# Dividing a graph layer's sums bank by bank, and moving part of two row folds and two residual sums on VectorE

## The chip, the cores and the metric

The kernel runs on one core of a Trainium2 chip. The metric is the time of one execution on the device, in microseconds (us), as the median of several runs. The five engines of the core work from queues of their own, each in the order in which the program issues to it; they are kept in step by semaphores.

## The reference, cut to what matters

Eight graphs of 1024 nodes with 128 channels each run through four residual layers: neighbour maximum, two graph attentions, and multi-head attention with 8 heads.

```python
h = jnp.maximum(_layernorm(x, axis=-1), 0.0)
x = x + _L0_gnn_ref(adj, h, ...)   # max over the first 25 neighbours, then a matmul and relu
h = jnp.maximum(_layernorm(x, axis=-1), 0.0)
x = x + _L1_gnn_ref(h, adj, ...)   # softmax(where(adj, relu(s_i + d_j))) @ (h @ W), then elu
h = jnp.maximum(_layernorm(x, axis=-1), 0.0)
x = x + _L2_gnn_ref(h, adj, ...)   # the same with leaky relu, no elu
h = jnp.maximum(_layernorm(x, axis=-1), 0.0)
x = x + _L3_gnn_ref(h, adj, ...)   # 8 heads of softmax(where(adj, q k^T / 4)) v, then Wo
```

## The kernel before

The 1024 nodes of a graph are 8 tiles (`T = 8`) of 128 partitions. A stage (`stages(g, par, a, n)`, written once for each engine) works on three graphs at once: layers 1, 2 and 3 of graph `g` (the two graph attentions and the heads), layer 0 of graph `a = g + 1` (called `beside`), and the neighbour lists of graph `n = g + 2` (called `ahead`). The order of the work on each engine is written out by hand in these `stages`. Graph 0 is "late" by one tile, so its stage calls `beside` pieces with numbers one lower; graph 7 has no `a`, graphs 6 and 7 have no `n`. Below, the two graph attentions are called by their index in the code, `l = 0` and `l = 1`.

**Layer 0 of the next graph.** GpSimd gathers the 25 neighbour rows of a tile into one of two buffers `rows` (tile `t` in buffer `t % 2`). VectorE folds the 25 rows to their maximum in `fold_rows(g, t, part)`: part 0 is line 713, part 1 lines 716 and 718, part 2 lines 721 and 727, of which 727 writes `agg` and raises `rows_used`. `reduce_rows` is all three parts. TensorE then transposes `agg` into bank `ABANK` of PSUM (`agg_T`, line 1683), ScalarE copies it out, TensorE makes the layer's output in the other part of the same bank (`agg_out`, lines 1689 to 1691), and VectorE adds the residual in `finish_rows` (line 737), which raises `abank_dve` by one for each tile. `agg_T(g, t)` waits for `rows_used` of tile `t` and for `abank_dve` of all tiles ahead of `t`:

```python
                pe.wait_ge(rows_used.sem, rows_used.of(g, t + 1))
                if t == 0:
                    pe.wait_ge(abank_act.sem, abank_act.of(g, 2))
                else:
                    pe.wait_ge(abank_dve.sem, abank_dve.of(g, t))
                pe.transpose(ps[:, ABANK, 0:P], agg[:, t % 2, :], ident[:, :]).then_inc(aggT_full.sem, 1)
```

**A graph attention.** On VectorE: `add_max` (line 800 eight times, then a chain of small operations up to line 819, which raises `c_ready`), `add_row` (line 824), `add_logits` (line 836 for each tile, with other work beside it), `add_out` (reciprocals line 849; for `l = 0` lines 857, 862, 866, for `l = 1` line 871), `norm_rows_B` (lines 576 to 600) and `apply_low` (line 778). On TensorE: `trans_x` (1735), `add_rows` (1745), `add_proj` (1754), `add_sources` (1762), `add_colsum` (1771), then, for `l = 1`, `agg_T` of tile 2 (1683), `add_attend` with mask matmuls (1788), `empty_sums` (1805), `agg_out` of tile 2, 24 filler matmuls (`keep_going`, line 1719), `c_rows` (1778), three more fillers, and the loop over 8 tiles (1836, 1838, 1796). The sums of the 8 tiles lie in three banks (`ADD_TILES`: tiles 0 to 2, 3 to 5, 6 and 7); TensorE raises `pv_full` as each bank is complete.

In the stage of graph 0, `agg_T` of the second stretch is not there; instead `listed` waits for `abank_dve` of 2 behind `empty_sums(0)` and ahead of the 24 fillers.

**The heads.** After `l = 1`, TensorE runs `trans_x`, `qkv` (1853, 1855, 1858), `agg_T` of tile 4 (tile 3 in graph 0), 26 fillers, and `first_scores` (1875). VectorE runs a fold, a `finish_rows`, `qkv` (lines 881, 887, 900), `mark_empties`, two pieces of a list, and `head_max` (line 915). The steps of `qkv` on VectorE alternate with copies on ScalarE. The parts of q and k go by DMA, issued by SyncE and ScalarE, into the stacks `stackq` and `stackk` (tile `U` in the trace), which `first_scores` waits for. `add_max` waits for the two matmul pairs of `add_rows` (line 1745) through `d_full`.

The steps of `stages` on TensorE around the change (`late` is 1 in graph 0 only):

```python
                add_colsum(g)
                if not late:
                    beside(agg_T, 2)
                add_attend(g, 1, lambda jt: listed(1, jt))
                ...
                qkv(g)
                beside(agg_T, 4 - late)
                keep_going(OUTB, 26)
                first_scores(g, lambda: beside(empties, g))
```

Of the kernel before, what the change touches and what calls it, by code (L numbers as in the profile page):

```python
# [17 lines left out]
ALU = mybir.AluOpType  # L18
# [3 lines left out]
B, N, C = 8, 1024, 128  # L22
P = 128
# [23 lines left out]
AW = C + 3  # L47
ADD_TILES = ((0, 3), (3, 6), (6, 8))
# [8 lines left out]
PIECES = 2 * ROUNDS + 2  # L57
JW = P // WB
CH_C = 1 + 6
LN_STEPS = 4 + 3 * NEWTON + 1  # L60
PICKED = 4
PICKED_SLOT = {0: 1, 1: 3, 2: 5, 3: 7}
# [26 lines left out]
def not_first(g):  # L89

    return not isinstance(g, int) or g > 0
# [18 lines left out]
def build(nc, x, adj, W0, b0, W1, a1, W2, a2, Wq, bq, Wk, bk, Wv, bv, Wo, bo, out):  # L110
    ctx = ExitStack()
    with ctx:
# [6 lines left out]
        def count(name, per, skip=0):  # L119
            return Count(sem(name), per, skip)  # L120
# [201 lines left out]
        cs_full = count("cs_full", 1)  # L322
        cs_ready = count("cs_ready", 1)
        pv_full = count("pv_full", 2 * len(ADD_TILES))
        ch_y = count("ch_y", 3 + 1)
        ye_ready = count("ye_ready", 1)
        x_taken = count("x_taken", 1)
        x_ready = count("x_ready", 2)
# [184 lines left out]
        def _(dve):  # L513
            V = dve
# [324 lines left out]

            def add_out(g, l):  # L840

                ch = Chain(ch_y, g, 3 * l)
                pvs = []
                for n, (t0, t1) in enumerate(ADD_TILES):
                    dve.wait_ge(pv_full.sem, pv_full.of(g, l * len(ADD_TILES) + n + 1))
                    m = t1 - t0
                    pv = ps[:, OUTB + n, 0:m * AW].rearrange("p (t c) -> p t c", t=m)
                    pvs.append((t0, t1, pv))
                    last = V.reciprocal(rden[:, t0:t1], pv[:, :, AW - 1])
                last.then_inc(ch.sem, 1)  # L850
                dve.wait_ge(ch.sem, ch.next())
                if l == 0:
                    dve.wait_ge(x_taken.sem, x_taken.of(g, 1))
                    if not_first(g):
                        dve.wait_ge(o_stored.sem, o_stored.before(g, 16))
                    for t0, t1, pv in pvs:
                        last = V.tensor_tensor(
                            y[:, t0 * C:t1 * C].rearrange("p (t c) -> p t c", c=C), pv[:, :, 0:C],
                            rden[:, t0:t1].rearrange("p (t a) -> p t a", a=1).broadcast_to([P, t1 - t0, C]), ALU.mult)
                    last.then_inc(ch.sem, 1)  # L860
                    dve.wait_ge(ch.sem, ch.next())
                    V.scalar_tensor_tensor(out=xB[:, :, :], in0=y.rearrange("p (t c) -> p t c", t=T), scalar=0.0,
                                           in1=xB[:, :, :], op0=ALU.max, op1=ALU.add).then_inc(ch.sem, 1)
                    dve.wait_ge(ch.sem, ch.next())
                    dve.wait_ge(ye_ready.sem, ye_ready.of(g, 1))
                    V.scalar_tensor_tensor(out=xB[:, :, :], in0=ye.rearrange("p (t c) -> p t c", t=T), scalar=1.0,
                                           in1=xB[:, :, :], op0=ALU.min, op1=ALU.add).then_inc(x_ready.sem, 1)
                else:
                    for t0, t1, pv in pvs:
                        for t in range(t0, t1):  # L870
                            last = V.scalar_tensor_tensor(out=xB[:, t, :], in0=pv[:, t - t0, 0:C],
                                                          scalar=rden[:, t:t + 1], in1=xB[:, t, :],
                                                          op0=ALU.mult, op1=ALU.add)
                    last.then_inc(x_ready.sem, 1)

            def qkv(g):
# [88 lines left out]
            def stages(g, par, a, n):  # L965

                def beside(what, *args):
                    if a is not None:
                        what(a, *args)

                def ahead(what, *args):
                    if n is not None:
                        what(n, *args)

                late = 1 if is_first(g) else 0

                def beside_first(jt):
                    if jt == 0:
                        empties_nan(g)
                    elif jt == 1:  # L980
                        ahead(stats_A, par)
                    elif jt == 2:
                        beside(lists, 3, 1 - par, ROUNDS + 2, ROUNDS + 4)
                    elif jt == 3:
                        beside(finish_rows, 0, 1 - par)
                        beside(lists, 3, 1 - par, ROUNDS + 4)
                        ahead(scales_A)
                    elif jt == 4:
                        beside(fold_rows, 2 - late, 0)
                    elif jt == 5:  # L990
                        beside(fold_rows, 2 - late, 1)
                    elif jt == 6:
                        ahead(make_key, 0, ABANK)
                    else:
                        beside(fold_rows, 2 - late, 2)

                def beside_second(jt):
                    if jt == 1 and not late:
                        beside(finish_rows, 2, 1 - par)
                    if late and jt in (3, 5, 7):  # L1000
                        beside(fold_rows, 2, (jt - 3) // 2)
                    if jt == 5:
                        ahead(make_key, 2, ABANK)
                    ahead(list_piece, 0, par, jt)

                add_max(g, 0)
                if not_first(g):
                    last_residual(0, y3_full.before(g, 1))
                add_row(g, 0)
                if not_first(g):  # L1010
                    last_residual(1, y3_full.before(g, 2))
                if is_first(g):
                    beside(reduce_rows, 0)
                add_logits(g, 0, beside_first)
                ahead(make_key, 1, ABANK)
                add_out(g, 0)
                norm_rows_B(g, 1)
                apply_low(g, 1)
                if not late:
                    beside(reduce_rows, 3)  # L1020
                beside(finish_rows, 1, 1 - par)
                add_max(g, 1)
                add_row(g, 1)
                add_logits(g, 1, beside_second)
                ahead(lists, 0, par, T)
                ahead(make_key, 3, ABANK)
                add_out(g, 1)
                norm_rows_B(g, 2)
                apply_low(g, 2)
                beside(reduce_rows, 4 - late)  # L1030
                beside(finish_rows, 3 - late, 1 - par)
                qkv(g)
                beside(mark_empties, 1 - par)
                ahead(lists, 1, par, 0, 2)
                head_max(g, 0, lambda: None)
                beside(finish_rows, 4 - late, 1 - par)
                beside(reduce_rows, 5 - late)
                head_max(g, 1, lambda: beside(finish_rows, 5 - late, 1 - par))
                ahead(lists, 1, par, 2, 4)
                ahead(make_key, 4, ABANK)  # L1040
                beside(reduce_rows, 6 - late)
                head_max(g, 2, lambda: beside(finish_rows, 6 - late, 1 - par))
                ahead(make_key, 5, ABANK)
                beside(reduce_rows, 7 - late)
                head_max(g, 3, lambda: beside(finish_rows, 7 - late, 1 - par))
                ahead(make_key, 6, ABANK)
                ahead(lists, 1, par, 4)
                if late:
                    beside(reduce_rows, T - 1)
                    ahead(lists, 2, par)  # L1050
                    ahead(make_key, 7, ABANK)
                    beside(finish_rows, T - 1, 1 - par)
                    beside(norm_rows_B, 0)
                    ahead(lists, 3, par, 0, ROUNDS + 2)
                    normalise(g)
                    ahead(reduce_rows, 0)
                else:
                    ahead(lists, 2, par)
                    ahead(reduce_rows, 0)
                    ahead(make_key, 7, ABANK)  # L1060
                    beside(norm_rows_B, 0)
                    ahead(lists, 3, par, 0, ROUNDS + 2)
                    normalise(g)
                ahead(reduce_rows, 1)
                if a is None:
                    last_residual(0, y3_full.of(g, 1))
                    last_residual(1, y3_full.of(g, 2))
# [93 lines left out]
        def _(act):  # L1161
# [133 lines left out]
                    beside_tile(jt)  # L1295

            def add_elu(g):
                act.wait_ge(ch_y.sem, ch_y.of(g, 2))
                A.activation(ye, y, ACT.Exp).then_inc(ye_ready.sem, 1)

            def qk_evac(g):
# [866 lines left out]
```

## Time and profile before

| | us |
|---|---|
| median of 3 runs | 2523.57 |
| lowest, highest | 2522.46, 2524.78 |
| the profiled execution | 2527.21 |
| its span, first to last instruction | 2525.0 |
| busy: PE, DVE, POOL, ACT | 2245.4, 2012.8, 1497.9, 1265.2 |
| mean granted TensorE clock | 0.966 |

PE is TensorE's matmuls, PEld its weight loads, DVE is VectorE, ACT is ScalarE, POOL is GpSimd. A line such as L737 is a line of the kernel before. A granted clock of 1.00 is 2.4 GHz, 0.50 is 1.2 GHz. In a timeline, a row is the start in us, the duration in us, the engine, the line, the operation, output <- input, the shapes and the count of merged instructions; brackets at the end tell how long the engine had been idle before it and what ended that.

### The profile page before, as it was taken

Reading aid. Unit: us, or ns where it says so; the run is one execution under the profiler, and the core shown is the slowest. Engines: PE = TensorE matmul, PEld = TensorE weight load, DVE = VectorE, ACT = ScalarE, POOL = GpSimd, SP = SyncE. Lnnn points to the kernel's source line nnn. Section 1 sums busy time; section 2 is a strip of 40 time slices with the busy share of each in tenths; the row PEclk is TensorE's granted clock in tenths of the full one; section 3 lists DMA queues with packets and bytes.
Section 4 is the critical chain, followed back from the end, with each engine's and each line's share of the span. In section 5 each row is a group of like instructions: output and inputs, shape, how many; then the busy total and the mean of one; then the engine's idle time right before and its main releaser. Section 6 shows DMA issues by size and latency. Waiting matters only on the chain. (4 is left out here: it accounts for less than half of the span.)

```text
span 2525.0 us, 44434 instructions
## 1 busy us (share of the span) xinstructions
PE 2245.4 (89%) x13612; PEld 1103.2 (44%) x13628; DVE 2012.8 (80%) x6212; ACT 1265.2 (50%) x1619; POOL 1497.9 (59%) x1509
## 2 busy tenths in 40 slices
PE   5896989978898898989899998989999998989898
PEld 2444643255432662336432563336532563346422
DVE  7889798786888888888888888888888778735763
ACT  5434336743367543673357533673357533572255
POOL 4775767777775777757675766757675777000000
PEclk9997999988999999999999999999999999999999
DMA  6762457545854567345764567445763458110100
GB/s 143 116 100 70 75 102 90 101 96 65 109 91 115 75 81 114 88 97 74 104 95 114 77 74 110 88 97 74 111 97 88 57 52 116 13 52 1 35 17 9
DMA packets 119034, 207.24 MB, mean 82 GB/s; under 512 B 40195, under 2 KB 65925, under 8 KB 118789
## 3 DMA queue, kind: packets, MB, share of 16 engines
q0 software_dynamic: 48000, 98.40, 36.3%
q1 hardware_dynamic: 60804, 71.56, 9.4%
q10 hardware_dynamic: 9984, 34.35, 4.3%
q8 instruction: 113, 1.85, 0.3%
q14 instruction: 133, 1.08, 0.1%
HBM read 170.20 MB, written 8.39 MB: 71 GB/s over the span
## 5 line engine op out<-in xcount | busy, mean ns | idle before, releaser
L500 POOL DMA_INDIRECT rows<-hscr,idx x1500 | 1496.6, 998 | 649.9 <-issue 527.4
L1350 ACT ACTIVATE U<-ps 128x1024 f32<-128x1024 f32 x512 | 521.7, 1024 | 349.0 <-PE ps L1918 326.9
L923 DVE CUSTOM_DVE_ANT_0 junk<-ps,mb 128x512 bf16<-128x512 f32 x768 | 510.8, 691 | 129.9 <-PE ps L1892 123.1
L1916 PE MATMUL ps<-U 99*128 99x512 bf16 x1024 | 391.0, 382 | 10.3 <-ACT U L1336 7.1
L1918 PE MATMUL ps<-mT,identbig 128*128 128x512 fp8e4 x1024 | 389.5, 380 | 0.0
L1892 PE MATMUL ps<-U 96*128 96x512 bf16 x768 | 293.7, 382 | 21.5 <-DVE mxp L923 9.8
L1929 PE MATMUL ps<-U,vaug 128*17 128x512 f32 x2048 | 269.6, 598 | 37.7 <-ACT U L1350 37.0
L1796 PEld LDWEIGHTS ps<-haug,U 128*128 128x128 f32 x2048 | 268.1, 204 | 3.4
L1796 PE MATMUL ps<-haug,U 128*128 128x131 f32 x2048 | 268.9, 289 | 0.0
L1719 PE MATMUL ps<-identb,onesb 128*128 128x512 bf16 (+1 forms) x1176 | 264.2, 364 | 0.0
L836 DVE SCALAR_TENSOR_TENSOR U<-U,dcs,ps 128x1024 f32<-128x1024 f32 x128 | 163.2, 1276 | 94.3 <-PE ps L1838 84.1
L1892 PEld LDWEIGHTS ps<-U 96*128 96x128 bf16 x768 | 74.1, 96 | 289.4 <-DVE mxp L923 231.5
L1916 PEld LDWEIGHTS ps<-U 99*128 99x128 bf16 x1024 | 100.1, 98 | 189.3 <-issue 82.2
L800 DVE CUSTOM_DVE_ANT_0 parts<-ps,mb 128x1024 bf16<-128x1024 f32 x128 | 149.0, 1221 | 26.1 <-PE ps L1745 12.5
L915 DVE CUSTOM_DVE_ANT_0 U<-ps,mb 128x1024 bf16<-128x1024 f32 x128 | 147.8, 1219 | 19.9 <-PE ps L1875 19.8
L1719 PEld LDWEIGHTS ps<-identb,onesb 128*128 128x128 bf16 x1176 | 112.0, 98 | 113.0 <-issue 1.2
L1294 ACT ACTIVATE U<-U,dcs 128x1024 f32<-128x1024 f32 x64 | 73.5, 1148 | 155.6 <-DVE U L836 155.5
L1918 PEld LDWEIGHTS ps<-mT,identbig 128*128 128x128 bf16 x1024 | 100.7, 98 | 88.4 <-issue 0.5
L1635 PE MATMUL ps<-U,parts 128*128 128x512 bf16 (+1 forms) x656 | 135.8, 360 | 1.2 <-issue 0.4
L1294 ACT ACTIVATE U<-U 128x1024 f32<-128x1024 f32 x64 | 67.6, 1056 | 121.6 <-DVE U L836 121.6
L1875 PE MATMUL ps<-U 96*128 96x512 bf16 x256 | 78.5, 389 | 44.8 <-DVE mxp L915 33.3
L1336 ACT ACTIVATE U<-ps 3x1024 bf16<-3x1024 bf16 x64 | 64.7, 1012 | 103.8 <-PE ps L1901 102.4
(226 smaller groups left out, 3064.7 us busy)
## 6 DMA issues: line engine op xcount, KB each, us to landing
adjk<-in_adj SPq DMA_DIRECT2D x64, 512.0 KB, 3.9
adjm<-in_adj ACTq DMA_DIRECT2D x64, 512.0 KB
rows<-hscr,idx POOLq DMA_INDIRECT x1500
U<-parts SPq DMA_DIRECT2D x744, 32.0 KB
x<-in_x SPq DMA_DIRECT2D x8, 512.0 KB
hscr<-hA SPq DMA_DIRECT2D x8, 512.0 KB
out_x<-U SPq DMA_DIRECT2D x8, 512.0 KB
U<-ones SPq DMA_DIRECT2D x64, 6.0 KB
```

The lines of the kernel that those rows point to most:

```text
L500: pool.indirect_dma_start(out=rows[:, t % 2, k * C:(k + 1) * C], out_offset=None, in_=hscr[par][:, :], in_offset=bass.IndirectOffsetOnAxis ...
L800: V.tensor_tensor_reduce(out=junk_add[:, t % 2, :], in0=banks(MXB), in1=mb[:, t, :], scale=1.0, scalar=-HUGE, op0=ALU.add, op1=ALU.max, ac ...
L836: V.scalar_tensor_tensor(out=Z[:, jt % 2, :], in0=NS, scalar=dcs[:, 0, jt:jt + 1], in1=banks(zbank(l, jt)), op0=ALU.max, op1=ALU.add).then ...
L915: V.tensor_tensor_reduce(out=junk_first[:, v % 2, :], in0=banks(2 * (v % 2)), in1=mb[:, t, :], scale=1.0, scalar=-HUGE, op0=ALU.add, op1=A ...
L923: V.tensor_tensor_reduce(out=junk[:, n * HALF:(n + 1) * HALF], in0=ps[:, MXB + n, :], in1=mb[:, t, n * HALF:(n + 1) * HALF], scale=1.0, sc ...
L1350: A.activation(PT3[:, n % 2, 2 * m:2 * m + 2, :], ps[:, 2 * m:2 * m + 2, :], ACT.Exp).then_inc(p_ready.sem, 1)
L1719: M(ps[:, bank, c0:HALF], onesb[:, :], rhs, start=True, stop=True)
L1796: last = M(o, PT[:, jt, t * P:(t + 1) * P], haug[:, jt, :], start=(l == 0 and jt == 0 and t == t0), stop=(jt == T - 1 and t == t1 - 1))
L1892: M(ps[:, MXB + n, :], stackq[0:KQ, h, t * P:(t + 1) * P], stackk[0:KQ, h, n * HALF:(n + 1) * HALF], start=True, stop=True).then_inc(mx_fu ...
L1916: M(o, stackk[0:KS, h, k * P:(k + 1) * P], stackq[0:KS, h, ih * HALF:(ih + 1) * HALF], start=True, stop=False)
L1918: last = M(o, identbig[:, :], mT[:, k, ih * HALF:(ih + 1) * HALF], start=False, stop=True)
L1929: last = M(ps[32 * c:32 * c + VW, OUTB, :], vaug[:, k, grp * GH + c // 2, :], PT3[:, n % 2, c, :], start=(k == 0), stop=(k == T - 1), tile ...
```

## The change

`add_out` made the reciprocals of all three banks, then multiplied all of them. Now it takes one bank at a time: its wait, its reciprocal, a wait for that reciprocal, its multiplications. The waits on `x_taken` and `o_stored` stand ahead of the first bank. In the stage, part 2 of the fold of tile 3 and the residual sum of tile 1 stand behind `add_max(g, 1)` instead of ahead of it, and part 2 of the fold of tile 4 and the residual sum of tile 3 stand behind `qkv(g)` instead of ahead of it (in graph 0: only the residual sum of tile 1 in the first place; fold of tile 3 and residual sum of tile 2 in the second). Nothing is changed on TensorE, GpSimd or SyncE, and on ScalarE only the number that `add_elu` waits for.

```diff
+CH_Y = len(ADD_TILES) + 2
...
-        ch_y = count("ch_y", 3 + 1)
+        ch_y = count("ch_y", CH_Y + len(ADD_TILES))
...
             def add_out(g, l):
 
-                ch = Chain(ch_y, g, 3 * l)
-                pvs = []
+                ch = Chain(ch_y, g, CH_Y * l)
+                if l == 0:
+                    dve.wait_ge(x_taken.sem, x_taken.of(g, 1))
+                    if not_first(g):
+                        dve.wait_ge(o_stored.sem, o_stored.before(g, 16))
                 for n, (t0, t1) in enumerate(ADD_TILES):
                     dve.wait_ge(pv_full.sem, pv_full.of(g, l * len(ADD_TILES) + n + 1))
                     m = t1 - t0
                     pv = ps[:, OUTB + n, 0:m * AW].rearrange("p (t c) -> p t c", t=m)
-                    pvs.append((t0, t1, pv))
-                    last = V.reciprocal(rden[:, t0:t1], pv[:, :, AW - 1])
-                last.then_inc(ch.sem, 1)
-                dve.wait_ge(ch.sem, ch.next())
-                if l == 0:
-                    dve.wait_ge(x_taken.sem, x_taken.of(g, 1))
-                    if not_first(g):
-                        dve.wait_ge(o_stored.sem, o_stored.before(g, 16))
-                    for t0, t1, pv in pvs:
+                    V.reciprocal(rden[:, t0:t1], pv[:, :, AW - 1]).then_inc(ch.sem, 1)
+                    dve.wait_ge(ch.sem, ch.next())
+                    if l == 0:
                         last = V.tensor_tensor(
                             y[:, t0 * C:t1 * C].rearrange("p (t c) -> p t c", c=C), pv[:, :, 0:C],
-                            rden[:, t0:t1].rearrange("p (t a) -> p t a", a=1).broadcast_to([P, t1 - t0, C]), ALU.mult)
+                            rden[:, t0:t1].rearrange("p (t a) -> p t a", a=1).broadcast_to([P, m, C]), ALU.mult)
+                    else:
+                        for t in range(t0, t1):
+                            last = V.scalar_tensor_tensor(out=xB[:, t, :], in0=pv[:, t - t0, 0:C],
+                                                          scalar=rden[:, t:t + 1], in1=xB[:, t, :],
+                                                          op0=ALU.mult, op1=ALU.add)
...
                 norm_rows_B(g, 1)
                 apply_low(g, 1)
                 if not late:
-                    beside(reduce_rows, 3)
+                    beside(fold_rows, 3, 0)
+                    beside(fold_rows, 3, 1)
+                add_max(g, 1)
+                if not late:
+                    beside(fold_rows, 3, 2)
                 beside(finish_rows, 1, 1 - par)
-                add_max(g, 1)
                 add_row(g, 1)
...
                 norm_rows_B(g, 2)
                 apply_low(g, 2)
-                beside(reduce_rows, 4 - late)
+                beside(fold_rows, 4 - late, 0)
+                beside(fold_rows, 4 - late, 1)
+                qkv(g)
+                beside(fold_rows, 4 - late, 2)
                 beside(finish_rows, 3 - late, 1 - par)
-                qkv(g)
                 beside(mark_empties, 1 - par)
...
             def add_elu(g):
-                act.wait_ge(ch_y.sem, ch_y.of(g, 2))
+                act.wait_ge(ch_y.sem, ch_y.of(g, CH_Y - 1))
```

## Rows read from the trace of the kernel before

**Rows 1.** The page: busy time, share of the span, instructions of each engine.
```profile
PE 2245.4 (89%) x13612; PEld 1103.2 (44%) x13628; DVE 2012.8 (80%) x6212; ACT 1265.2 (50%) x1619; POOL 1497.9 (59%) x1509
```

**Rows 2.** The chain of waits in graph 7 (start, us, engine, tile, line, count).
```profile
2299.39 1.13 DVE outT L778 x4
...
2302.05 3.40 PE ps L1745 x4
2305.59 1.22 DVE parts L800
```

**Rows 3.** Timeline of DVE, graph 3, the division of l = 0.
```profile
1159.88 0.17 DVE L849 RECIPROCAL rden<-ps 128x3 f32<-128x3 f32 x1
...
1160.96 0.17 DVE L849 RECIPROCAL rden<-ps 128x2 f32<-128x2 f32 x1 [0.27 <-PE ps L1796]
1161.17 1.35 DVE L857 TENSOR_TENSOR U<-ps,rden 128x384 f32<-128x384 f32 x3
```

**Rows 4.** Timeline of DVE, graph 3, the division of l = 1.
```profile
1215.69 0.17 DVE L849 RECIPROCAL rden<-ps 128x3 f32<-128x3 f32 x1
...
1216.98 2.16 DVE L871 SCALAR_TENSOR_TENSOR xB<-ps,rden,xB 128x128 f32<-128x128 f32 x8
1219.18 1.64 DVE L576 BATCH_NORM_STATS2 lnB<-xB 128x6 f32<-128x128 f32 x8
```

**Rows 5.** Timeline of DVE, graph 3, fold of tile 3 and maxima of l = 1.
```profile
1174.40 0.43 DVE L721 TENSOR_TENSOR rows<-rows 128x256 f32<-128x256 f32 x1
...
1175.16 0.28 DVE L737 SCALAR_TENSOR_TENSOR xA<-ps,x 128x128 f32<-128x128 f32 x1
1175.36 1.22 DVE L800 CUSTOM_DVE_ANT_0 parts<-ps,mb 128x1024 bf16<-128x1024 f32 x1
...
1186.46 0.18 DVE L819 TENSOR_TENSOR c<-csc,c 128x8 bf16<-128x8 f32 x1
1187.34 0.68 DVE L824 COPY c3row<-ps 3x1024 bf16<-3x1024 bf16 x1 [0.70 <-PE ps L1778]
```

**Rows 6.** Timeline of PE, the same stretch of graph 3.
```profile
1172.57 1.98 PE L1745 MATMUL ps<-outT,wdst 128*128 128x512 f32 x4
...
1177.99 1.96 PE L1771 MATMUL ps<-haug,ones 128*1 128x131 f32 x16
1179.88 0.33 PE L1683 MATMUL ps<-ident,agg 128*128 128x128 f32 x1
...
1182.67 2.79 PE L1719 MATMUL ps<-identb,onesb 128*128 128x256 bf16 x24
1186.69 0.61 PE L1778 MATMUL ps<-identb,c 128*3 128x128 bf16 x8 [1.23 <-DVE c L819]
```

**Rows 7.** Timeline of PE, graph 1: c_rows of l = 1 after an idle stretch.
```profile
611.22 1.02 PE L1778 MATMUL ps<-identb,c 128*3 128x128 bf16 x8 [5.21 <-DVE c L819]
```

**Rows 8.** Windows of PE: stretch, us, PE busy (count), granted clock, DMA share, GB/s.
```profile
608.00:612.00 4.00, 0.78 (x8) 0.57 0.32 44
612.00:616.00 4.00, 4.00 (x14) 0.50 1.01 49
```

**Rows 9.** Windows of PE: the loop of l = 1 in graphs 1 and 3.
```profile
612.27:643.13 30.86, 30.86 (x202) 0.84 0.83 103
1187.34:1216.78 29.44, 29.42 (x202) 0.88 0.70 105
```

**Rows 10.** Timeline of DVE, graph 3, from the fold of tile 4 to the scores.
```profile
1229.29 0.28 DVE L737 SCALAR_TENSOR_TENSOR xA<-ps,x 128x128 f32<-128x128 f32 x1
1229.49 2.06 DVE L881 SCALAR_TENSOR_TENSOR U<-ps,bqk,parts 128x512 f32<-128x512 f32 x3
...
1234.53 1.28 DVE L900 TENSOR_TENSOR vaug<-ps,bvb 128x512 f32<-128x512 f32 x2
...
1238.73 1.21 DVE L915 CUSTOM_DVE_ANT_0 U<-ps,mb 128x1024 bf16<-128x1024 f32 x1
```

**Rows 11.** Timeline of PE, graph 3, the same stretch.
```profile
1232.03 0.27 PE L1683 MATMUL ps<-ident,agg 128*128 128x128 f32 x1
1232.13 5.78 PE L1719 MATMUL ps<-identb,onesb 128*128 128x512 bf16 x26
```

**Rows 12.** Timeline of PE, graph 2: the first scores.
```profile
950.61 0.61 PE L1875 MATMUL ps<-U 96*128 96x512 bf16 x2 [2.69 <-DMA U<-parts]
```

## What the change should do to the time

> **What bounds the kernel now.** I read the page first, then the chain of waits, then the timelines of DVE and PE of one middle graph, then windows with the granted clock. The page says that PE is busy 89% and DVE 80% [rows 1], and part of PE's time is filler, so neither share tells what an edit is worth; the order of the work at each of the places touched does. In the chain of waits the reader is to see that between the attention layers the end goes back and forth: DVE normalises (L778), PE projects (L1745), DVE takes the maxima (L800), each waiting for the other [rows 2]. So a microsecond taken from DVE or from PE at these places is a microsecond of the whole; nothing runs ahead of it. Rows are of graph 3; the pattern stands in every stage with small differences, which I name.
>
> **Part 1, the division bank by bank.** Before, the first reciprocal starts at 1159.88 and the products at 1161.17, 1.29 us later [rows 3], though three dependent reciprocals are only 3 x 0.21 = 0.63 (0.17 each and 0.04 to the next dependent operation); the rest is waiting for the later banks. After it, 0.63 + 1.35 = 1.98 of dense work from 1159.88 would end at 1161.86 where it ended at 1162.52: 0.65 less. For l = 1, eight sums issue at a pitch of about 0.26 (2.16 for eight), so 0.63 + 2.16 = 2.79 from 1215.69 ends at 1218.5, where the next step began at 1219.18 [rows 4]: again 0.65 less. Two added waits a layer are in the 0.04 each. Nothing hides a loss here: PE has fillers until about 1 us before it needs L778, so it follows the earlier DVE. Bounds: 0.4 (a bank comes later than I think) to 0.8. 16 times (8 graphs, 2 layers) it would be 10.4 us, if what follows followed.
>
> By the Trainium skill (VectorE: DVE Perf Modes, "The DRAIN you can't avoid") the next operation waits for the pipe to empty and a semaphore between costs nothing; the eight sums are 0.34 each and yet take 2.16, not 2.74 [rows 4], so the trace shows an overlap which the new waits break three times. By the page the part is worth 0.7, by the rows 0.65: no matter for the sum.
>
> **Part 2, the fold of tile 3 and the residual sum of tile 1 behind the maxima (graphs 1 to 6).** On DVE alone: L721, L727 and L737 hold the engine from 1174.40 to 1175.36, 0.96 us [rows 5]. The maxima need L1745, which ends at 1172.57 + 1.98 = 1174.55 [rows 6]; L800 began 0.14 after it where DVE was free [rows 2]. So add_max can start 0.67 earlier. Behind it the three take the place of an idle 0.70 before L824 [rows 5] and reach 0.27 beyond. Net gain 0.4, if nothing but DVE counted.
>
> But the residual sum is waited for. It raises abank_dve; TensorE's agg_T of tile 2 waits for abank_dve of 2, which is the sums of tiles 0 and 1. It stands in TensorE's queue behind L1771 and ahead of everything else of add_attend: masks, empty_sums, agg_out, 24 fillers, c_rows. Today it runs at 1179.88, and c_rows at 1186.69, of which 1.23 is idle [rows 6]: 5.58 us of work that lies beside DVE's maxima. After the change it can start only when the maxima, fold and sum are done, and the 5.58 comes behind them in line. In numbers: c_ready at 1186.64 - 0.65 - 0.67 = 1185.3; the fold's end and the sum take 1.04 and a wait: 1186.5. PE, done with L1771 at 1179.3, is idle for 7.2 us. Then 5.58 at the full clock gives c_rows at 1192.1, 5.4 later than today.
>
> The clock comes on top. In graph 1 PE was idle for 5.21 us ahead of c_rows [rows 7] and the granted clock went to 0.50, that is 1.2 GHz, for the stretch behind it [rows 8]; L1745 is 3.40 for four at that level [rows 2] and 1.98 at the other [rows 6]. After 7.2 idle I take the lower level for some 4.4 us of the 5.58 us of work, which costs half of it, 2.2 (bounds 0 and 3.4): c_rows at 1194.3, L824 at 1195.0. The loop that follows is bound by PE: 30.86 at a mean clock of 0.84 and 29.44 at 0.88 are both 25.9 at full clock [rows 9]. Part of its low stretch may now fall ahead of it; I take 28.7 (bounds 27.9 and 29.44). The third bank is then full at 1223.7 instead of 1216.78: **+6.9 us a graph** (bounds +3.9 and +8.8), six times 41.4. DVE's earlier fold parts, GpSimd (rows_used of tile 3 comes 11 us later, a few us ahead of the end of tile 4's gather) and ScalarE's copy behind agg_T wait for nothing new.
>
> In graph 0 only the sum moves, and TensorE waits for it ahead of the 24 fillers (2.79 us [rows 6]). c_rows then comes 0.3 + 2.79 behind c_ready instead of 0.05, +3.0, less 0.65 of part 1, plus up to 2.8 for the clock, less up to 1.5 in the loop: **+3.3** (bounds +1 and +5.3). Graph 7 has no such work.
>
> **Part 3, the fold of tile 4 and the residual sum of tile 3 behind q, k, v (graphs 0 to 6).** On DVE L881 started at 1229.49 [rows 10] and could start some 0.9 earlier; but the steps alternate with ScalarE's copies, and worked through in order L900 starts only about 0.55 earlier. The sum again is waited for: agg_T of tile 4 (L1683 at 1232.03) stands on PE behind q, k, v and ahead of 26 fillers of 5.78 us and the first scores [rows 11]. Those fillers ended at 1237.91, and the scores' DMAs had landed by then; L915 followed at 1238.73 [rows 10]. Now: L900 at 1234.53 - 0.65 - 0.55 = 1233.3, its two take 1.2, the fold's end and the sum 1.04, so agg_T at 1235.6 instead of 1232.03 and, PE being free at 1231.4, 4.2 us of idle. The fillers end at 1241.4 at the full clock and L915 follows at 1242.0: +3.3. With the lower level for about 3.4 us behind the idle, 1.7 more: **+4.9** (bounds +3.3 and +6.7). In graphs 0, 2, 4 and 6 the scores start later today, since PE waits for the stacks' DMAs (2.69 in graph 2 [rows 12], about as long in the others but graph 0); this hides part: **+2.6** (bounds +0.9 and +4.5). Three times 4.9 and four times 2.6 is 25.1. The list pieces that follow on DVE (3 us) hide behind the fillers.
>
> **The sum.** 41.4 + 3.3 + 25.1 = 69.8, less 1.3 in graph 7, where only part 1 works (in the others its 0.65s are in the terms): +68.5. The profiled execution took 2527.21, so 2595.7; the median of the runs is 3.6 lower, and I forecast 2592 on its scale. Bounds added up: 6 x 3.9 + 1 + 3 x 3.3 + 4 x 0.9 - 1.3 = +37, and 6 x 8.8 + 5.3 + 3 x 6.7 + 4 x 4.5 - 1.3 = +95.
>
> **The rivals.**
> - *The clock stays at its upper level.* The idle stretches are refilled with dense fillers, and the loop of l = 1 is as today. The clock terms fall away: 6 x 5.4 + 2.4 + 3 x 3.3 + 4 x 0.9 - 1.3 = +47, 2571. Against it stands graph 1, where 5.21 of idle was enough [rows 7, 8]; for it, that part 3's 4.2 is shorter. The Trainium skill (TensorE: Matmul & The Clock Gate, "What's actually happening") sets the ramp's penalty under 1% of a span; by that page the clock could add at most 25 us to the +47, 2596, against my 21.
> - *The lower level lasts longer,* as after graph 1's idle, where the loop ran at a mean of 0.84 instead of 0.88 [rows 9]: 3 us more of it at 13 places is 1.5 x 13 = 20 more, 2612.
> - *The other side: TensorE is not held.* If agg_T's condition were met by work that doesn't move (it would be if it counted the sum of tile 0 alone), PE runs under DVE as today. Then 10.4 from part 1, 6 x 0.4 from part 2 and some 0.5 in each of four graphs from part 3 are gained: -15, 2509. It decides itself at one point, whether line 737 stands ahead of L1683 in the trace; today it does everywhere, and the count asked for includes tile 1 (tile 3).
> - *The delay is swallowed* by waits further on (DMAs of the stacks, gathers): half of part 3 and part of part 2 gone, 2545. GpSimd and DMA have slack, but the chain here passes through PE and DVE, so I see no place for it.
>
> **How the numbers follow.** Forecast 0.57, upper clock 0.16, longer lower level 0.18, swallowed 0.06, not held 0.03. The range reaches down to the upper-clock case and up beyond the longer one: 2555 to 2622. A measurement of this kernel can tell about 0.2% from no change; slower 0.96, same 0.01, faster 0.03.
>
> **What would show it.** In the profile after: PE idle of about 7 us ahead of L1683 in the stretch between L1771 and the masks, ended by DVE's L737 (part 2), six times, and of about 4 us behind L1858, seven times (part 3); c_rows 5.6 us or more behind L1683 with no idle before it; granted clock at 0.50 in both stretches; the divisions 0.65 shorter. The prediction is wrong if L1683 isn't held, and its size is off if the clock term isn't some 2 us a place.

## The result, and the profile after

| | before | after |
|---|---|---|
| median of 5 runs, us | 2524.78 | 2606.48 |
| lowest, highest | 2522.46, 2527.38 | 2597.18, 2606.91 |
| ratio, 95% interval | | 1.0315 [1.0296, 1.0335] |
| span of the profiled execution | 2525.0 | 2604.6 |
| mean granted TensorE clock | 0.966 | 0.950 |

The changed kernel is slower by 3.2%, some 80 us. The forecast was 2592 in a range of 2555 to 2622.

In the kernel after, the lines on VectorE are one or three further (737 is 738, 800 is 801, 849 is 852), `qkv`'s and `head_max`'s one less (900 is 899, 915 is 914), those on TensorE four further (1683 is 1687, 1778 is 1782); the sums of line 871 are now line 860. In the kernels of the experiments, TensorE's transposition `agg_T` has a number between 1682 and 1687, and the first scores one between 1874 and 1884. The page after, busy time, and the group of the fillers, answers to [rows 1]:

```profile
PE 2278.4 (87%) x13628; PEld 1115.2 (43%) x13628; DVE 2012.7 (77%) x6212; ACT 1264.3 (49%) x1619; POOL 1483.1 (57%) x1509
...
L1723 PE MATMUL ps<-identb,onesb 128*128 128x512 bf16 (+1 forms) x1176 | 289.4, 392 | 4.4 <-DVE xA L738 4.4
```

The same group before (busy us, mean ns of one):

```profile
L1719 PE MATMUL ps<-identb,onesb 128*128 128x512 bf16 (+1 forms) x1176 | 264.2, 364 | 0.0
```

DVE's busy time is the same: the engine whose code was changed does the same work. PE's grew by 33 us with the same 13628 weight loads (the trace before lacks 16 records of matmuls), mostly since more of them ran at the lower clock: the same 1176 fillers alone take 25 us more. The rest of the 80 us is idle time. Who waited for whom, on PE (waiting tile and line, releaser, us in total, times, longest), after:

```profile
PE ps L1687 <- DVE xA L738: 77.5, 13, 13.1
```

and the same pair before:

```profile
PE ps L1651 <- DVE xA L737: 0.9, 1, 0.9
```

A wait of 77.5 us for VectorE's residual sum, 13 times, has come up at the transposition `agg_T`: six times in the first place, seven in the second. (L1651 lies at the start of the program; no row had L1683 waiting for L737.) The timeline of PE after, graph 3, first place, answers to [rows 6]:

```profile
1204.23 1.96 PE L1775 MATMUL ps<-haug,ones 128*1 128x131 f32 x16
1213.15 0.48 PE L1687 MATMUL ps<-ident,agg 128*128 128x128 f32 x1 [6.96 <-DVE xA L738]
1213.42 1.91 PE L1792 MATMUL ps<-mT,identbig 128*128 128x512 fp8e4 x4
1215.27 1.67 PE L1809 MATMUL ps<-colsum,erow 1*128 1x131 f32 x6
...
1218.24 3.85 PE L1723 MATMUL ps<-identb,onesb 128*128 128x256 bf16 x24
1222.02 0.61 PE L1782 MATMUL ps<-identb,c 128*3 128x128 bf16 x8
```

and that of DVE, which answers to [rows 5]:

```profile
1200.94 1.23 DVE L801 CUSTOM_DVE_ANT_0 parts<-ps,mb 128x1024 bf16<-128x1024 f32 x1 [0.34 <-PE ps L1749]
...
1211.96 0.18 DVE L820 TENSOR_TENSOR c<-csc,c 128x8 bf16<-128x8 f32 x1
...
1212.81 0.28 DVE L738 SCALAR_TENSOR_TENSOR xA<-ps,x 128x128 f32<-128x128 f32 x1
1222.66 0.68 DVE L825 COPY c3row<-ps 3x1024 bf16<-3x1024 bf16 x1 [9.56 <-PE ps L1782]
```

The reader is to see the order in time: the maxima end at 1212.14, the sum at 1213.09, only then TensorE's transposition, and behind it all that used to run beside the maxima. The idle of DVE ahead of the row copy has gone from 0.70 to 9.56 us. From the transposition to the row transposition there is no idle time, and it takes 8.87 us for what was 5.58 of work: the fillers take 3.85 for 2.79, the four mask matmuls 1.91 for 1.03. The windows of PE (stretch, us, PE busy, granted clock, DMA share, GB/s) say why:

```profile
1207.00:1210.00 3.00, 0.00 (x0) 1.00 0.51 46
1210.00:1213.00 3.00, 0.00 (x0) 0.53 0.89 42
1213.00:1216.00 3.00, 2.85 (x8) 0.50 0.96 42
1216.00:1219.00 3.00, 3.00 (x14) 0.50 1.01 44
1219.00:1222.00 3.00, 3.00 (x22) 0.76 0.76 33
```

The clock fell to its lower level, 1.2 GHz, in the idle stretch and came back only some 7 us into the work behind it. Graph 1 differs: there TensorE was idle for 13.11 us, since VectorE waited 6.11 us for a gather ahead of its fold, and in the kernel before there were already 5.21 us of idle ahead of the row transposition [rows 7].

The second place, graph 3: DVE answers to [rows 10], PE to [rows 11].

```profile
1267.37 1.28 DVE L899 TENSOR_TENSOR vaug<-ps,bvb 128x512 f32<-128x512 f32 x2
1268.57 0.42 DVE L722 TENSOR_TENSOR rows<-rows 128x256 f32<-128x256 f32 x1
...
1269.32 0.28 DVE L738 SCALAR_TENSOR_TENSOR xA<-ps,x 128x128 f32<-128x128 f32 x1
1278.82 1.23 DVE L914 CUSTOM_DVE_ANT_0 U<-ps,mb 128x1024 bf16<-128x1024 f32 x1 [6.27 <-PE ps L1879]
```

```profile
1269.65 0.47 PE L1687 MATMUL ps<-ident,agg 128*128 128x128 f32 x1 [4.13 <-DVE xA L738]
1269.92 8.32 PE L1723 MATMUL ps<-identb,onesb 128*128 128x512 bf16 x26
1278.08 0.60 PE L1879 MATMUL ps<-U 96*128 96x512 bf16 x2
```

```profile
1269.00:1272.00 3.00, 2.35 (x6) 0.50 0.92 247
1272.00:1275.00 3.00, 3.00 (x8) 0.50 0.94 276
1275.00:1278.00 3.00, 3.00 (x15) 0.99 0.36 93
```

The same picture: 4.13 us of idle, then the 26 fillers, which take 8.32 us where they took 5.78, for some 5 us of it at the lower clock, then the scores, for which DVE has been waiting 6.27 us.

The division, l = 1 of graph 3, answers to [rows 4]:

```profile
1249.61 0.17 DVE L852 RECIPROCAL rden<-ps 128x3 f32<-128x3 f32 x1
1249.82 0.87 DVE L860 SCALAR_TENSOR_TENSOR xB<-ps,rden,xB 128x128 f32<-128x128 f32 x3
1250.61 0.17 DVE L852 RECIPROCAL rden<-ps 128x3 f32<-128x3 f32 x1
...
1251.79 0.61 DVE L860 SCALAR_TENSOR_TENSOR xB<-ps,rden,xB 128x128 f32<-128x128 f32 x2
1252.52 1.64 DVE L577 BATCH_NORM_STATS2 lnB<-xB 128x6 f32<-128x128 f32 x8
```

The next step began at 1252.52, 2.91 us behind the first reciprocal; before it was 3.49. So the division does gain, 0.58 us here; that of l = 0 gains 0.66 (2.01 us from its first reciprocal to the next step, for 2.67).

**Where the 80 us are.** Each graph can be cut at three events that both kernels have: the first reciprocal of l = 0, that of l = 1, and the first maximum of the scores (L915, L914). The second cut holds the first place, the third the second place (change of its length, us, after less before):

| graph | 0 | 1 | 2 | 3 | 4 | 5 | 6 | 7 |
|---|---|---|---|---|---|---|---|---|
| l = 0's to l = 1's division | 2.1 | 7.1 | 7.3 | 7.3 | 7.4 | 10.0 | 11.3 | -1.0 |
| l = 1's division to the scores | 3.3 | 4.0 | 2.6 | 6.2 | 3.1 | 6.2 | 3.0 | -0.7 |

Graphs 0 to 6 make +52.3 and +28.4, graph 7, where only the division is changed, -1.7. All that lies between these stretches, which is three quarters of the span, makes +0.6. The sum is the 79.6 by which the spans differ.

### The profile page after: what moved, and what is told of

Read it like the earlier page. It is cut to its first block and busy times, and to the rows that moved or that the text cites. A ratio compares the mean times of both kernels' runs of the same rounds, so it can differ in the third digit from the quotient of the medians.

```text
span 2604.6 us, 44434 instructions
## 1 busy us (share of the span) xinstructions
PE 2278.4 (87%) x13628; PEld 1115.2 (43%) x13628; DVE 2012.7 (77%) x6212; ACT 1264.3 (49%) x1619; POOL 1483.1 (57%) x1509
## 5 line engine op out<-in xcount | busy, mean ns | idle before, releaser
L1896 PE MATMUL ps<-U 96*128 96x512 bf16 x768 | 292.9, 381 | 21.3 <-DVE mxp L922 9.7
L1723 PE MATMUL ps<-identb,onesb 128*128 128x512 bf16 (+1 forms) x1176 | 289.4, 392 | 4.4 <-DVE xA L738 4.4
L914 DVE CUSTOM_DVE_ANT_0 U<-ps,mb 128x1024 bf16<-128x1024 f32 x128 | 147.8, 1220 | 49.4 <-PE ps L1879 35.8
L1723 PEld LDWEIGHTS ps<-identb,onesb 128*128 128x128 bf16 x1176 | 122.2, 107 | 133.9 <-issue 17.7
L714 DVE TENSOR_TENSOR rows<-rows 128x1536 f32<-128x1536 f32 x60 | 105.3, 1755 | 9.4 <-DMA rows<-hscr,idx 9.4
```

Source lines behind the costliest of these rows:

```text
L914: V.tensor_tensor_reduce(out=junk_first[:, v % 2, :], in0=banks(2 * (v % 2)), in1=mb[:, t, :], scale=1.0, scalar=-HUGE, op0=ALU.add, op1=A ...
L1723: M(ps[:, bank, c0:HALF], onesb[:, :], rhs, start=True, stop=True)
L1896: M(ps[:, MXB + n, :], stackq[0:KQ, h, t * P:(t + 1) * P], stackk[0:KQ, h, n * HALF:(n + 1) * HALF], start=True, stop=True).then_inc(mx_fu ...
```

## The experiments

The theory: TensorE is held, in its own queue, by a residual sum (in the second place also by the fold) that VectorE now does later; idle TensorE then loses its clock. The rivals: VectorE's new order costs by itself; the late folds delay GpSimd's gathers; the two added waits eat the division's gain; the clock comes back for nothing. Where a kernel is compared with "part 1 alone", that is the first experiment.

**Part 1 alone (e1_division).** The changed kernel with both places put back.

```diff
                 if not late:
-                    beside(fold_rows, 3, 0)
-                    beside(fold_rows, 3, 1)
-                add_max(g, 1)
-                if not late:
-                    beside(fold_rows, 3, 2)
+                    beside(reduce_rows, 3)
                 beside(finish_rows, 1, 1 - par)
+                add_max(g, 1)
...
-                beside(fold_rows, 4 - late, 0)
-                beside(fold_rows, 4 - late, 1)
-                qkv(g)
-                beside(fold_rows, 4 - late, 2)
+                beside(reduce_rows, 4 - late)
                 beside(finish_rows, 3 - late, 1 - par)
+                qkv(g)
```

> Part 1 alone: the division bank by bank, folds and residual sums where they were before. If the division is worth about 0.62 us a layer, as the sum of loop and division in the profile after suggests, and nothing behind it swallows that, 16 x 0.62 = 10 us less than before, a ratio of 0.996. Rival: the fillers of TensorE, or the two added waits, swallow it; then 1.000.

Measured: 2517.49, ratio 0.9952 [0.9934, 0.9969]: 12 us less, 8 to 17. The division is a gain, and the loss is in the two places.

**The first place only (e2_first_place), the second place only (e3_second_place).** Each is part 1 with one half of the second diff above left as changed.

> Part 1 and the first place only (fold part 2 of tile 3 and sum of tile 1 behind the second layer's maxima); the second place as before. If the cost is TensorE held at the transposition of tile 2's maximum, the profile after gives 10.9 us between the maxima's end and the row transposition in six graphs, 4.6 in graph 0, less some 1.2 in each loop and 0.65 ahead of the maxima: about +59 less 10 of part 1, 2574. Rival, that GpSimd's gathers or the folds are what comes late: they are moved by 11 us in the first place and 6 in the second, but GpSimd stands idle for several us behind either, so it would give 2515 to 2530 here.

> Part 1 and the second place only (fold part 2 of tile 4 and sum of tile 3 behind q, k and v). If TensorE held ahead of its 26 fillers is the cost, the stretch from the v sum to the first scores is 7.3 longer in odd graphs and 4.2 in even ones, less 0.5 ahead of it: +33 less 10 of part 1, 2548, and the two places add up to the whole (2574 + 2548 - 2515 = 2607). Rival, that one late gather is behind both: then this run alone would have the whole cost or none of it, and the sum would miss by 20 or more.

Measured: 2560.44, 1.0131 [1.0111, 1.0152], and 2549.82, 1.0090 [1.0071, 1.0110]. Over part 1 alone that is 43 and 32 us in the medians. The second is what the hold predicts, the first 14 us less than I expected. Both places cost, so no single late gather is behind them. But they don't add up: 43 + 32 over part 1 would be 2592 to 2593, and the ratios would add up to 1.0269 where the changed kernel has 1.0315. The waits of PE for the DMAs of the stacks tell part of it. Part 1 alone comes first, then the first place only; the changed kernel has no such row:

```profile
PE ps L1874 <- DMA U<-parts: 13.6, 8, 3.5
```

```profile
PE ps L1685 <- DVE xA L738: 48.5, 6, 13.3
...
PE ps L1877 <- DMA U<-parts: 5.9, 4, 2.2
```

With the first place alone, the stretch from l = 1's division to the scores is shorter than before by 8.5 us in graphs 0 to 6 (8.3 in the repetition below), while with part 1 alone it is as before (-0.1; the profiled execution of that kernel was 9 us above its median): behind the first delay TensorE waits less for the stacks, which gives some of the loss back. With the second place changed this stretch is 28.4 longer than before (29.6 in the kernel with the second place alone), whether or not the first is: the long hold covers all waiting for the stacks, and there is nothing left to give back.

**Both again on one chip (e11_changed_again, e9_first_again).** No edit.

> The changed kernel again, on one chip with its first place alone. Its two places measured one by one add up to 1.0269 of the kernel before, the whole to 1.0315. If the costs are independent, this run lies 32 us over the first place alone (1.0138 apart); if one makes the other worse, by the phase of the clock or by the DMAs of the stacks, it is 40 to 50 over.

> Part 1 and the first place only, again, as the partner of the run above: 1.013 of the kernel before if the first measurement stands.

Measured: 2603.41, 1.0298 [1.0275, 1.0320], and 2560.40, 1.0116 [1.0098, 1.0134]. The second place costs 43 us on top of the first, and 32 on top of part 1: together they cost more than one by one, since what the first place alone gets back further on is gone once the second is changed too. The difference of the two, 11 us, is not much larger than the intervals; the stretches above give 7 of it, and the rest is not explained.

**The fold alone behind the maxima (e4_fold_only).**

```diff
                     beside(fold_rows, 3, 1)
+                beside(finish_rows, 1, 1 - par)
                 add_max(g, 1)
                 if not late:
                     beside(fold_rows, 3, 2)
-                beside(finish_rows, 1, 1 - par)
```

> Part 1, and in the first place only the fold's part 2 moved behind the maxima; tile 1's residual sum stays ahead of them, the second place is as before. TensorE waits there for the sum of tile 1 and the fold of tile 2, not for the fold of tile 3. So if the sum is what holds TensorE, the whole cost of this place is gone and the maxima still start when TensorE's projection is ready: six times some 0.5 us less than with part 1 alone, 2512. Rival, that the late fold holds it (through rows_used, GpSimd or the aggregate's buffer): 2560 or more.

Measured: 2512.02, 0.9941 [0.9924, 0.9959]. All of the first place's loss is gone although the fold, with its `rows_used`, is as late as in the changed kernel. So in the first place the gathers and the aggregate's buffer are not the cause; one instruction of 0.28 us, in another place, is. Against part 1 alone the gain (0.9952) is within the intervals.

**The fold alone behind q, k, v (e5_second_fold).** The same edit in the second place, the first as before.

> Part 1, and in the second place only the fold's part 2 of tile 4 behind q, k and v; tile 3's residual sum ahead of them. TensorE's transposition of tile 4's maximum needs both, so it stays held by the fold: DVE releases it 0.2 us earlier than with both moved, 2546 to 2548. Rival, that here too only the residual sum holds it: 2515.

Measured: 2548.03, 1.0108 [1.0088, 1.0128], level with the second place only. Here the fold holds TensorE, as the waits of that kernel say (seven of the eight; the eighth, of 0.9 us, is in the kernel before too):

```profile
PE ps L1684 <- DVE agg L728: 28.3, 8, 4.0
```

The two places look alike, and the same half step is free in the one and costs everything in the other, because `agg_T` of tile 2 needs tile 2's fold and tile 1's sum, but tile 4's needs tile 4's fold too. The residual sum alone behind q, k, v was not run; by the count that `agg_T` asks for it would hold TensorE as well.

**The wait alone (e10_wait_alone).** Part 1, nothing moved, and one line for TensorE:

```diff
                 if not late:
+                    if a is not None:
+                        pe.wait_ge(c_ready.sem, c_ready.of(g, 2))
                     beside(agg_T, 2)
```

> Part 1 alone, with one wait added and nothing moved: in graphs 1 to 6 TensorE waits for the end of the second layer's maxima ahead of the transposition of tile 2's maximum. If a hold at that point of TensorE's queue is the whole cost of the first place, this gives nearly what the first place gave: its 43 over part 1, less some 4 for graph 0, less 1.1 x 6 since no fold and sum lie between, plus 0.65 x 6 since the maxima don't start earlier: about +36, 2552. Rival, that DVE's order costs by itself: clearly under 2535.

Measured: 2560.71, 1.0118 [1.0096, 1.0139], as much as the whole first place (2560.40 on the same chip) and nearly 9 us more than I had worked out. In the timeline of PE, graph 3:

```profile
1188.98 1.96 PE L1770 MATMUL ps<-haug,ones 128*1 128x131 f32 x16
1197.78 0.47 PE L1682 MATMUL ps<-ident,agg 128*128 128x128 f32 x1 [6.83 <-DVE c L820]
```

VectorE's order is that of part 1 alone, and the loss is there. A hold at this point of TensorE's queue is enough for it.

**Fillers in the idle stretches (e6_fillers).** The changed kernel, TensorE held as long as before, but busy:

```diff
                 if not late:
+                    if a is not None:
+                        keep_going(3, 34)
                     beside(agg_T, 2)
...
                 qkv(g)
+                if a is not None:
+                    keep_going(OUTB, 20)
                 beside(agg_T, 4 - late)
```

> The changed kernel with filler matmuls on TensorE in the two idle stretches: 34 of 512 columns (7.3 us) ahead of the transposition of tile 2's maximum, 20 (4.3 us) ahead of that of tile 4. Nothing else is moved; TensorE is held as long as before, but busy. If part of the loss is the lower granted clock behind the idle stretches, the 10.9 us from the maxima's end to the row transposition fall to about 6.7 (1.1 for fold and sum, 5.6 of work), and the second place loses 1.7 to 3.4 a graph: 6 x 4 + 7 x 2 = 38 less than the changed kernel, 2568; the loops may give some of it back. Rival, that the hold alone makes the loss and the clock comes back without cost: 2607 as the changed kernel.

Measured: 2568.38, 1.0178 [1.0156, 1.0199]: 38 us less than the changed kernel (35 by the ratios) with 54 filler matmuls more in each of graphs 1 to 6, and 20 in graph 0. The timeline of PE, graph 3:

```profile
1203.42 7.51 PE L1723 MATMUL ps<-identb,onesb 128*128 128x512 bf16 x34
1210.77 0.27 PE L1687 MATMUL ps<-ident,agg 128*128 128x128 f32 x1
1210.88 1.03 PE L1792 MATMUL ps<-mT,identbig 128*128 128x512 fp8e4 x4
...
1213.50 2.79 PE L1723 MATMUL ps<-identb,onesb 128*128 128x256 bf16 x24
```

All durations are those of the upper clock level again (1.03 and 2.79 for 1.91 and 3.85), and TensorE is held hardly longer: in graph 3 the transposition starts 0.4 us behind the end of the residual sum. So somewhat less than half of the loss of the changed kernel, 38 of about 90 over part 1 alone, is the clock, and the rest is the hold.

**TensorE released (e7_release).** The first place as changed on VectorE (second as before), but in graphs 1 to 6 `agg_T` of tile 2 stands behind `c_rows`, its output matmuls behind the loop's first tile, and the 24 fillers ahead of the second masks.

```diff
-                if not late:
-                    beside(agg_T, 2)
-                add_attend(g, 1, lambda jt: listed(1, jt))
+                add_attend(g, 1, lambda jt: listed(1, jt),
+                           (lambda: beside(agg_T, 2)) if a is not None and not late else None)
...
+                    if after_rows is not None:
+                        keep_going(3, 24, 2 * P)
                     masks(1)
...
-                    keep_going(ABANK, 24, 2 * P)
+                    if after_rows is None:
+                        keep_going(ABANK, 24, 2 * P)
...
                     keep_going(MXB + 1, 3)
+                    if after_rows is not None:
+                        after_rows()
...
-                    elif jt == -1:
+                    elif jt == 0 and not late:
                         beside(agg_out, 2)
```

> DVE as with the first place only, but TensorE's transposition of tile 2's maximum and its output matmuls are moved too: the transposition behind the row transposition, the output behind the first tile of the loop; the 24 fillers run ahead of the masks, in another bank, in graphs 1 to 6 (graph 0 as in the changed kernel). DVE has the same order and the same delay of the sum. If the hold in TensorE's queue is the cost, it is gone in six graphs: about 2515 to 2522 (part 1's gain, 0.4 a graph on DVE, up to 1 a graph back for the output matmuls now in the loop, some 3 to 4 in graph 0). Rival, that DVE's new order itself costs: 2574 as with the first place only.

Measured: 2536.28, 1.0059 [1.0040, 1.0079]. The hold is gone (no row of L738 as a releaser of this transposition) and with it about half of the first place's loss, but 19 us more than part 1 alone stay (27 by the ratios, as the kernel before was faster beside this run), where 0 to 5 were expected. That was a miss. The loop of l = 1 took 32.66 us in graph 3, where it took 29.44 before [rows 9].

**Released, and no idle (e8_no_idle).** The same with `keep_going(3, 38, 2 * P)` for `keep_going(3, 24, 2 * P)`.

> As the kernel with TensorE's transposition and output released (first place), but with 38 instead of 24 fillers ahead of the masks, so that TensorE isn't idle for 1.5 us ahead of the row transposition. That kernel's loops of l = 1 took 32.4 to 33.9 us with 10 us or more at the lower clock, against 28.8 to 30.3 with 3.4 to 6.8 in part 1 alone. If the idle 1.5 us in front is what keeps the clock low for longer, its loops fall to about 31 and the kernel to about 2525. Rival, that the output matmuls now in the loop and the weak matmuls at its head do it: 2536 as before.

Measured: 2517.40, 0.9952 [0.9935, 0.9968]: 14 fillers a graph, 1.5 us of work put into an idle of 1.55 us (graph 3) ahead of the row transposition, take 19 us off the kernel, 27 by the ratios. In the traces the loops of graphs 1 to 6 are 18.5 us shorter together. The loops of graph 3, with 24 fillers and with 38:

```profile
1196.03:1228.69 32.66, 32.14 (x211) 0.84 0.74 99
```

```profile
1190.84:1220.34 29.50, 28.98 (x211) 0.94 0.74 105
```

The same 211 matmuls, a mean clock of 0.84 and 0.94. So the miss of the last kernel was the clock again, by a gap of 1.5 us. With it gone the kernel is level with part 1 alone (0.9952 both): VectorE's new order by itself costs nothing that can be measured here.

**A version that beats both (e12_best).** The last kernel, with the residual sum of graph 0 ahead of the maxima.

```diff
+                else:
+                    beside(finish_rows, 1, 1 - par)
                 add_max(g, 1)
                 if not late:
                     beside(fold_rows, 3, 2)
-                beside(finish_rows, 1, 1 - par)
+                    beside(finish_rows, 1, 1 - par)
```

> The kernel with TensorE's transposition released and 38 fillers, and in graph 0 the residual sum of tile 1 back ahead of the maxima. Graph 0 held TensorE for 4.9 us behind the maxima's end in that kernel; without it the kernel should be some 4 to 5 less, 2513, a ratio of 0.993 to 0.994, level with the kernel in which only the fold was moved (0.9941). Rival, that the stretch of graph 0 is covered by something else: 0.9952 as measured.

Measured: 2509.96, 0.9922 [0.9902, 0.9942]: 20 us less than before by the ratio, 3.8% less than the changed kernel. Against the fold alone (0.9941) and part 1 alone (0.9952) the intervals overlap, so only the gain over the kernel before is shown.

## Why the prediction was right, and where its sizes were off

- **That TensorE is held:** shown. The wait for line 738 is there 13 times, the wait alone makes the first place's loss, and the fold alone doesn't. That a delay at these places is a delay of the whole came out too: all stretches between them changed by 0.6 us together. The hold's size was read well in graph 3: idle 6.96 us where 7.2 was worked out, 4.13 where it was 4.2. The 13.11 us of graph 1 were not worked out ahead of the run.
- **Part 1:** 10.4 less was forecast, 12 (8 to 17) measured; 0.66 and 0.58 in graph 3, where 0.65 stood.
- **Part 2, the step that was mis-sized.** 41.4 + 3.3 = 44.7 was forecast for this stretch, and the profile has 52.3. Four of the six graphs are close (7.1 to 7.4 for 6.9), but by luck: two terms were off and nearly cancelled. The clock term ahead of the loop was taken as 2.2 us, with 3.4 as its bound, and it is 3.3 in graph 3 (8.87 for 5.58) and 3.9 to 4.6 in the others, beyond the bound. The loop, from the row copy to the first reciprocal, took 28.35 us before in graph 3, and by the forecast's 0.7 given back it would take 27.6; it took 26.95 there and 25.9 in graphs 1, 2 and 4. In graph 5 the loop gave nothing back and in graph 6 it took 1.4 us more than before, and these two are 3 and 4 us over. Repeated (e11), the same graphs are at 7.1 and 8.2, so this differs between executions. Graph 0 is 2.1 where 3.3 was forecast; its loop gave back 1.9, more than the 1.5 taken as the most.
- **Part 3:** 25.1 forecast, 28.4 in the profile. The odd graph 3 is 6.2 for 4.9: the transposition and the fillers took 8.4 us (1269.65 to 1278.08) where 7.5 was taken, once more the clock. The even graphs 2, 4 and 6, where the DMAs of the stacks hide part, are 2.6 to 3.1 for 2.6.
- **Graph 7:** -1.7 for -1.3.
- **The sum:** +68.5 forecast, +79.6 in the profiles; 7.6 of the 11 missing are in part 2, 3.3 in part 3.
- **The rivals.** That TensorE is not held: refuted. The clock stays at its upper level: refuted as an account of the change, but its time, 2571, is nearly what the kernel with fillers in the idle stretches took, 2568, which bears out the size of the hold. The lower level lasts longer, at 2612: nearest to what was measured; the lower level lay behind the idle for about 7 us, not 4.4. The delay is swallowed: not so in the changed kernel; with the first place alone 8.5 us of it came back further on. Filling the idle stretches showed the clock to be worth 35 to 38 us here, 1.3 to 1.5% of the time. The Trainium skill (TensorE: Matmul & The Clock Gate, "What's actually happening") puts the ramp's penalty below 1% of a typical kernel's span, which would be 25 us as an estimate; in this kernel, with 13 such stretches, it is more, and the measurement decides.

## What to carry to other kernels

Before an instruction is moved later on one engine, look up who waits for its semaphore and what stands behind that waiter in its own queue: 0.28 us of VectorE work, 11 us later, cost 43 us, because 5.6 us of TensorE work a graph had been running unseen beside the step it was moved past, and because the clock fell while TensorE waited. Two edits that look alike must each be followed to the count that is waited for: the same fold is free in one place and costs 30 us or more in the other. And where a hold can't be avoided, keep TensorE busy through it.

## What the runs showed of the hardware that I had not expected

- A gap of 1.55 us on TensorE ahead of the row transposition (graph 3) went with a mean granted clock of 0.84 in the loop behind it, and 0.94 with the gap filled; filling it in graphs 1 to 6 was worth 19 us (27 by the ratios). In graph 1, where 6.7 us of idle stayed, the loop gained only 0.3 us.
- The clock can be at its lower level while the profile shows PE busy throughout. In the kernel with the fold alone, graph 3, PE is busy for 4.00 of 4.00 us, on the row matmuls at the loop's head, ahead of which it had been idle for only 0.49:

```profile
1180.00:1184.00 4.00, 3.49 (x27) 1.00 0.92 44
1184.00:1188.00 4.00, 4.00 (x16) 0.51 0.95 41
```

- Added filler matmuls made the changed kernel faster by 1.3 to 1.5% with no other change.
